# Four orders of work in a fused attention and feed-forward kernel: row scaling, row statistics, the routing table's addition, and one wait for stored zeros

### What is the reference?

```python
x = x + _L1_xattn_ref(_layernorm(x, axis=-1), ctx_512, L1_xattn_Wq, L1_xattn_Wkv_expand, L1_xattn_Wout)
x = x + _L1_ffn_ref(_layernorm(x, axis=-1), L1_ffn_w_router, L1_ffn_w_gate, ...)

# in the attention
scores = jnp.einsum('bhqd,bhkd->bhqk', qh, kh) * inv_sqrt_d
scores = jnp.where(causal, scores, jnp.finfo(scores.dtype).min)
attn = jax.nn.softmax(scores, axis=-1)
out = jnp.einsum('bhqk,bhkd->bhqd', attn, vh)

# in the mixture of experts
logits = xf @ w_router.T
top_vals, top_idx = jax.lax.top_k(logits, K)      # K = 4 of 64
w_tok = jax.nn.softmax(top_vals.astype(jnp.float32), axis=-1)
...
combined = jnp.zeros_like(xf).at[tok_ec.reshape(-1)].add(contrib)
```

### What was edited?

Row scaling moves from the head of a step to behind `soft`. The row statistics move to the head of a step's routing units. The table's addition on VectorE becomes a unit of its own, `tab`, behind the centring of the next step, with a semaphore of its own. ScalarE waits for the stored zeros at the output unit of chunk 2, not of chunk 0, of batch 0. The splitting of the output weights shares the semaphores of the query weights.

```diff
@@ step(t) @@
         out = []
-        n = t - M - 2
-        if n >= 0 and n % M < ST:
-            out.append(("r_scale", n // M, n % M))
         if t + 2 < STEPS:
             out.append(("s", *divmod(t + 2, M)))
+        n = t - M - 6
+        if n >= 0 and n % M < ST and n % HALF == 1:
+            out.append(("tab", n // M, n % M // HALF))
...
         if t + 2 < STEPS:
             out.append(("soft", *divmod(t + 2, M)))
+        n = t - M - 2
+        if n >= 0 and n % M < ST:
+            out.append(("r_scale", n // M, n % M))
@@ routing(g) @@
-        for lag, kinds in ((5, ("rt",)), (4, ("r_exp", "rc", "r_w")), (3, ("rl",)), (2, ("rx",)), (1, ("r_stats",))):
+        for lag, kinds in ((1, ("r_stats",)), (5, ("rt",)), (4, ("r_exp", "rc", "r_w")), (3, ("rl",)), (2, ("rx",))):
@@ end of the plan @@
-             ("rl", LAST, 1), ("rt", LAST, 0), ("unit", 2), ("r_exp", LAST, 1), ("rc", LAST, 1),
-             ("r_w", LAST, 1), ("unit", 3), ("rt", LAST, 1), ("slots",), ("unit", 4), ("unit", 5), ("xg", 0)]
+             ("rl", LAST, 1), ("rt", LAST, 0), ("tab", LAST, 0), ("unit", 2), ("r_exp", LAST, 1), ("rc", LAST, 1),
+             ("r_w", LAST, 1), ("unit", 3), ("rt", LAST, 1), ("tab", LAST, 1), ("slots",), ("unit", 4), ("unit", 5), ("xg", 0)]
@@ banks: what frees the bank of rt @@
+                elif u[0] == "rt":
+                    FREED[u] = (tabbed, 2 * u[1] + u[2] + 1)
@@ ScalarE @@
-                    if u == ("o", 0, 0):
+                    if u == ("o", 0, 2):
                         act.wait_ge(zero_stored, 16)
@@ VectorE @@
-                elif kind == "rt":
+                elif kind == "tab":
                     tabulate(u)
```

More of the change, by code:

```diff
@@ L709, in main_block @@
         v20_ld = part_ld[0:PR]
-        out_stored, wo_hi_done, wo_lo_done = semaphores("o_stored", "a_wo_hi_done", "a_wo_lo_done")
-        ACT_FREES, DVE_FREES = ("up", "rx"), ("x0", "q0", "p0", "fx", "kv", "vv", "x", "q", "p", "o", "rc", "rt")
+        out_stored, tabbed = semaphores("o_stored", "r_tabbed")
+        ACT_FREES, DVE_FREES = ("up", "rx"), ("x0", "q0", "p0", "fx", "kv", "vv", "x", "q", "p", "o", "rc")
         SPLIT = ("x0", "q0", "p0", "fx", "x", "q", "p", "o")
@@ L716, in main_block @@
         for u in plan:
-            if u[0] in ACT_FREES + DVE_FREES + ("rl",):
+            if u[0] in ACT_FREES + DVE_FREES + ("rl", "rt"):
                 TURNS[u] = len(TURNS)
@@ L1186, in project @@
                 if b == 0:
-                    pe.wait_ge(wo_lo_done, KT)
+                    pe.wait_ge(wq_lo_done, 2 * KT)
                     pe.wait_ge(sum_done, LAST * ST + st + 1)
@@ L1514, in _ @@
                     act.wait_ge(wo_ld, 16)
-                    act.copy(wo_hi[:, k, :], wo_raw[:, k, :]).then_inc(wo_hi_done, 1)
+                    act.copy(wo_hi[:, k, :], wo_raw[:, k, :]).then_inc(wq_hi_done, 1)
                 elif kind == "up":
@@ L1700, in tabulate @@
                 n = 2 * u[1] + u[2]
+                u = ("rt",) + u[1:]
                 dve.wait_ge(t_full, full(u))
@@ L1703, in tabulate @@
                 if n == 0:
-                    dve.tensor_copy(tabs[:, :, :], got).then_inc(t_dve, 1)
+                    dve.tensor_copy(tabs[:, :, :], got).then_inc(tabbed, 1)
                 else:
                     dve.wait_ge(*FREED[("rt", (n - 1) // 2, (n - 1) % 2)])
-                    dve.tensor_tensor(tabs[:, :, :], tabs[:, :, :], got, ALU.add).then_inc(t_dve, 1)
+                    dve.tensor_tensor(tabs[:, :, :], tabs[:, :, :], got, ALU.add).then_inc(tabbed, 1)
             def make_slots():
@@ L1833, in _ @@
                     k = u[1]
-                    dve.wait_ge(wo_hi_done, k + 1)
+                    dve.wait_ge(wq_hi_done, KT + k + 1)
                     dve.tensor_tensor(wo_lo[:, k, :], wo_raw[:, k, :], wo_hi[:, k, :].bitcast(F32),
-                                      ALU.subtract).then_inc(wo_lo_done, 1)
+                                      ALU.subtract).then_inc(wq_lo_done, 1)
                 elif kind == "s":
```

### What does the profiler show before the change?

One profiled execution on the slowest core, in us unless ns is written; L12 is line 12 of the kernel. 1 busy time (PEld: TensorE's weight loads), 2 busy tenths in 40 slices (PEclk: granted clock), 3 DMA queues, 4 the chain that ended last, 5 costly groups with the idle time before them and its releaser, 6 DMA issues.

```text
span 1539.0 us, 18091 instructions
## 1 busy us (share of the span) xinstructions
PE 1409.1 (92%) x6912; PEld 1003.0 (65%) x6912; DVE 698.6 (45%) x1311; ACT 373.1 (24%) x671; POOL 397.3 (26%) x419
## 2 busy tenths in 40 slices
PE   6989999999999999999985778786999999999997
PEld 4668888888888888887763667665544444444444
DVE  3457776765435225145357877774411111111127
ACT  3323333334322212212322322221211111111110
POOL 1001111112215215225323332332312222222216
PEclk9999999999989999999997899998999999999999
DMA  8942223434311001001114031327599999999998
GB/s 243 351 146 69 86 73 95 120 102 123 89 61 55 1 28 56 0 28 46 51 55 171 20 110 37 114 97 270 215 354 395 398 392 396 397 398 399 397 395 312
DMA packets 113205, 274.90 MB, mean 179 GB/s; under 512 B 19552, under 2 KB 36960, under 8 KB 113120
## 3 DMA queue, kind: packets, MB, share of 16 engines
q1 hardware_dynamic: 92784, 232.05, 40.8%
q10 hardware_dynamic: 13456, 25.43, 4.4%
q0 software_dynamic: 6880, 16.26, 4.2%
HBM read 232.02 MB, written 41.68 MB: 178 GB/s over the span
## 4 chain that ended last, share of the span: by engine, by line
PE 68%; DVE 14%; issue 4%; POOL 3%; ACT 2%; DMA 2%; DVEq 0%; ACTq 0%; POOLq 0%
PE sc L1283 10%; PE tb L116 6%; PE tb L118 6%; PE tb L117 6%; PE acc L116 5%; PE acc L118 5%; PE acc L117 5%; PE acc L1307 5%; PE acc L1261 5%; PE sc L118 2%; PE sc L117 2%; PE sc L116 2%; PE acc L1257 2%; DVE a_probs L1634 1%; DVE a_mx L1630 1%
## 5 line engine op out<-in xcount | busy, mean ns | idle before, releaser
L938 POOL TENSOR_TENSOR f_h_lo<-f_h,f_h_hi 128x512 fp32r<-128x512 f32 x64 | 83.1, 1298 | 308.3 <-ACT f_h_hi L1529 308.3
L1885 DVE TENSOR_TENSOR e_h<-e_sg,sc 128x384 f32<-128x384 f32 x32 | 17.7, 554 | 236.3 <-PE sc L1283 236.3
L1792 DVE TENSOR_TENSOR f_h<-f_relu 128x512 f32<-128x512 f32 x64 | 53.5, 836 | 134.6 <-ACT f_relu L1525 129.3
L116 PE MATMUL tb<-f_xt_hi,up_hi 128*128 128x512 f32 x256 | 104.3, 407 | 2.2 <-DVE a_kbd L1823 2.2
L118 PE MATMUL tb<-f_xt_lo,up_hi 128*128 128x512 f32 x256 | 102.4, 400 | 0.0
L117 PE MATMUL tb<-f_xt_hi,up_lo 128*128 128x512 f32 x256 | 102.3, 400 | 0.0
L116 PE MATMUL acc<-dn_hi,f_h_hi 128*128 128x512 f32 x256 | 100.0, 391 | 0.5 <-POOL f_h_lo L938 0.5
L118 PE MATMUL acc<-dn_lo,f_h_hi 128*128 128x512 f32 x256 | 99.7, 389 | 0.0
L117 PE MATMUL acc<-dn_hi,f_h_lo 128*128 128x512 f32 x256 | 99.6, 389 | 0.0
L111 POOL TENSOR_TENSOR e_carriers<-ident 1x1 f32<-1x1 f32 x62 | 23.2, 374 | 288.8 <-ACT e_y L1602 284.7
L1307 PE MATMUL acc<-e_wd,e_ht 128*64 128x512 f32 x384 | 89.5, 601 | 8.1 <-DVE e_ht L1888 8.1
(11 more groups left out here) (273 smaller groups left out, 3340.1 us busy)
## 6 DMA issues: line engine op xcount, KB each, us to landing
e_wd<-in_L_ffn_w_down SPq DMA_DIRECT2D x64, 768.0 KB, 18.7
e_wg<-in_L_ffn_w_gate SPq DMA_DIRECT2D x64, 768.0 KB, 17.7
e_wu<-in_L_ffn_w_up SPq DMA_DIRECT2D x64, 768.0 KB, 20.1
v_d<-f_v ACTq DMA_DIRECT2D x16, 512.0 KB, 4.9
z_v_raw<-v_d SPq DMA_DIRECT2D x64, 128.0 KB, 2.7
o_part<-sums_d SPq DMA_DIRECT2D x16, 512.0 KB, 10.1
sums_d<-zero_row ACTq DMA_DIRECT2D x1, 4352.0 KB, 15.4
f_wq<-in_L_xattn_Wq SPq DMA_DIRECT2D x16, 256.0 KB, 4.5
```

Source lines behind the costliest of these rows:

```text
L116: pe.matmul(out, l_hi, r_hi, start=first, stop=False)
L938: pool.tensor_tensor(h_lo[:, c % 2, :], h_f[:, :], h_hi[:, c % 2, :].bitcast(F32), ALU.subtract)\
L1792: dve.tensor_tensor(h_f[:, :], relu[:, :], relu[:, :], ALU.mult).then_inc(h_done, 1)
```

### How long did it take before?

| what | value |
|---|---|
| time, median of 3 runs | 1551.02 us (1548.22 to 1551.25) |
| the profiled execution's own time | 1540.8 us |
| its span | 1539.0 us |
| busy, share of the span: PE / DVE / ACT / POOL | 92% / 45% / 24% / 26% |
| chain that ended last, share of the span | PE 68%, DVE 14%, issue 4%, POOL 3%, ACT 2%, DMA 2% |
| 840 to 880 us: busy PE / DVE / ACT / POOL | 26.46 / 26.30 / 10.79 / 10.68 us of 40, granted clock 0.81 |
| 960 to 1000 us: busy PE / DVE / ACT / POOL | 31.88 / 28.54 / 10.78 / 14.17 us of 40, granted clock 0.91 |

### What happened to the run time?

The kernel now needs 0.86% less time.

The changed kernel took 1535.82 us (median of 4, 1533.19 to 1537.69) beside 1549.87 us before (median of 4, 1548.22 to 1551.25). The ratio is 0.9914, 95% interval 0.9892 to 0.9935: 10 to 17 us faster. The forecast was 1538 us.

A forecast was written before the change was run, and what follows sets the result against it. No engine is full in layer 1's attention; waits in the TensorE, VectorE and ScalarE cycle set the end. Terms -11 - 6 + 4 = -13 us, from 1551 to 1538 us, 8 times in 10 between 1528 and 1547.

The forecast's parts named there:

- The zeros' wait, forecast -11 us: ScalarE's 13.84 us stand for the stored zeros in layer 1's attention: asking four steps later removes about 11.8 us, taken as 11.
- The rival: Zeros' wait only handed on to loads sharing the DMA engines, bank and later scaled row lengthening steps: about 1556 us; slower 0.07.
- Statistics and scaling, forecast -6 us: VectorE's row scaling, three batches: centring starts about 3.5 us earlier, scaled row comes later for transposition; 2 us each, 6 us.
- The table's addition, forecast +4 us: Bank freed only behind the next centring, so the probabilities' transposition and its queue wait: 1.5 us in three batches, about 4 us.
- A shift here reaches the end undiminished: Experts' stage starts when layer 1's attention and routing end, so a shift in that attention reaches the kernel's end in full.

### Why the prediction's total held, with two of its terms mis-sized

The kernel became 14 us faster (1549.87 to 1535.82 us, ratio 0.9914). The main cause is that two waits are gone, and the larger part is not the one that was forecast as the largest. With the row statistics first and the row scaling behind the sum, VectorE no longer stands for the reciprocal root (18.4 us in twelve waits before, none after): with these two orders added to the zeros' edit, the kernel went from 1540.82 to 1525.66 us, 15.2 us. ScalarE no longer stands 13.8 us for the stored zeros, which it asks for four steps later: this edit alone took the kernel from 1548.75 us (15 executions of the kernel before) to 1540.82, 7.9 us. The delayed addition to the routing table took back 10.2 us (1525.66 to 1535.82). The shares hang on the order in which the edits are added: with the table's addition already late, the two orders bring 11.0 us (1546.8 to 1535.82), and without them the late addition costs 6.0 us (1540.82 to 1546.8). That the sum met the measured time is luck: two terms were too small, with opposite signs.

- **The zeros' wait, forecast -11 us.** The mechanism and the size were right: ScalarE's idle time in front of the output cast went from 13.84 to 1.98 us, and the step across it went from 20.22 and 19.66 us (two traces) to 10.11 and 9.13, that is 9.6 to 11.1 us less. The 7.9 us that this edit alone brought by the times is a difference of medians with an interval of 5 to 11 us. The rival, that the wait is only handed on to the loads beside the store, fell: no step behind it became longer.
- **Statistics and scaling, forecast -6 us: much too small.** The forecast was 3.5 us a batch for the removed wait, less 1.5 us for the scaled row that comes later. The first half was about right: with the statistics moved ahead of the choice, and only the zeros' wait and the table's addition changed beside it, the kernel went from 1546.8 to 1537.06 us, 9.7 us, and each of the three stretches of steps with scaled rows became 3.2 to 4.1 us shorter. The deduction is the step that failed: moving the scaling behind the sum as well won 4.1 us in those stretches and gave back 2.5 behind them, where a cost of 4.5 us had been counted. It frees the head of a step of an instruction of 0.55 us and of a wait of about 1 us; the other three rows of a batch had this wait too, of which I had counted the long one alone. The scaling's own net, 1.2 us by the times, is not settled: the intervals overlap. With both orders changed and the table's addition left as before, the stretches with scaled rows became 14.75 us shorter and the two behind them 3.4 longer, 11.3 us net in the steps. The times say 15.2; in the two traces most of the other 4 us lies ahead of the first centring (793.56 and 790.47 us), where these edits change nothing, and its cause is open.
- **The table's addition, forecast +4 us: too small.** The hold itself was foreseen: the transposition of the probabilities starts 1.66 us behind the centring (1.7 forecast) where it had started 1.05 us ahead of it, 2.7 us later. I had named the cast, the exponentials and a projection as queueing behind it, but counted 1.5 us a batch, less than the delay itself. Two things were missed. First, the projection's twelve matmuls, the ranks and the next scores stand behind the transposition on TensorE and move by the whole 2.7 us. The Trainium skill has the rule in "PSUM — Partial Sum Buffer", section "Engine vs sequencer instructions": "MATMULs start and complete in program order". The trace agrees: the projection's matmuls follow the transposition without a wait of their own, and none stands in the 2.54 us of idle time ahead of it. Second, that idle time is followed by a lower granted clock, 0.63 of 2.4 GHz on average beside 1.00 with the addition put back, and the way from the transposition to the ranks took 4.84 us (922.08 to 926.92) instead of 3.18 before (928.34 to 931.52). So the step to the next centring took 11.23 us instead of 7.26 in batch 1, and 10.32 instead of 5.95 in batch 2. Part of that came back: VectorE had stood 7.4 us in three waits for the table's own matmuls, and no longer does. With the addition put back, 1535.82 became 1525.66 us, 10.2 us; with it added to the zeros' wait alone, 1540.82 became 1546.8, 6.0 us. The stretches with a table show 5.6 to 6.0 us in either case, from two batches and not three: the third batch's table falls behind the last centring, where no cost of it was separated.
- **The sum.** -11 - 6 + 4 = -13 us met -14 us because two terms were too small by similar amounts with opposite signs. In the steps of two traces taken one after the other it is -10.5 (zeros) - 14.6 (scaled rows) + 9.0 (behind them: 5.6 to 6.0 for the table, the rest what the scaled rows give back) = -16.1 us, and the stretches ahead of and behind the stage, which vary from one execution to the next, make 13.9 us of it.
- **"A shift here reaches the end undiminished": held from the experts' first rows on.** From there to the end it was 429.91 us before and 430.11 after, and 429.5 to 430.3 in every other trace. Between the last centring and those rows the time varies, 68.9 and 73.2 us in two traces of the kernel before, so a shift of a few us can't be followed through it in one trace.

### What carries over to other kernels?

When an edit holds a bank longer, price everything that stands behind the held instruction on an in-order engine, up to the next instruction that the cycle needs, and not the instruction alone. A reordering bundled from four moves should be timed without each of them: here one of them cost 10 of the 23 us that the others won, and a total that met its forecast hid it. For a buffer's hand-over to a DMA, put the wait at the first unit that really writes that address; here that unit came 32 us behind the store's issue, more than the 15 to 16 us that the store took to land.

### What did the runs show of the hardware?

- A short stand of TensorE can cost twice. After 2.54 us of idle time its matmuls of the same shape went from 0.23 us apart to 0.43 us apart, with a granted clock of 0.50, that is 1.2 GHz, from 924 to 926 us, and 1.7 us were lost on top of the wait. The clock fell to 0.50 behind this stand in both batches of all four traces with the late addition. The Trainium skill has these levels in "TensorE: Matmul & The Clock Gate", section "What's actually happening": full rate has to be earned by activity; the rows agree. It does not follow every stand: in one trace TensorE stood 2.78 us ahead of 835.48 us, and the clock stayed at 1.00 from 835.4 to 838.5 us.
- One program's profiled executions differed by 7.8 us in span (1539.0 and 1546.8 us), 4.3 us of it between the last centring of the attention and the experts' first rows. In the 20 us from 1040 us the granted clock was 0.68 in one and 0.50, that is 1.2 GHz, in the other; sixteen small logits matmuls took 2.00 us in the first and 3.68 us in the second. Ahead of that, TensorE had stood for 4.80 and 4.67 us.
- The step that had held the wait for the zeros took 9.13, 10.11 or 11.28 us in traces of kernels that have the same code there, and the granted clock from 842 to 849 us was 1.00, 0.81 and 0.59 in that order. A single step's change of 1 to 2 us is thus no evidence where the clock differs, while an undisturbed stretch (the four steps behind it, 24.27 to 24.35 us in all eight traces) repeats to a tenth of a microsecond.
